# Residual rows added by features in the scaling, and one block's last steps placed earlier in the tail

## The edit

The residual of blocks 2 and 3 is no longer added by TensorE as rows of tokens. A copy of it by features is built on VectorE from the high and the low part of the feed-forward input, for block 2 in the loop and for block 3 in the tail, and VectorE adds it in the operation that scales the last projection. The matmuls against the identity that turned and added become transposes. In the tail, block 2's last projection stands behind tile 0 of block 3's second hidden layer (it was tile 1), its scaling ahead of the split of tile 1 (it was tile 2), its turn one place earlier in block 3's last projection, and half of its statistics between the two halves of block 3's last split.

```diff
@@ -307,6 +307,7 @@
         half_act = sem("last_tile_half_act")
         half_high = sem("last_tile_half_high")
         half_split = sem("last_tile_half_split")
+        last_features = sem("last_x_by_features")
         rest_hidden = sem("rest_hidden")
         rest_act = sem("rest_act")
         rest_high = sem("rest_high")
@@ -348,6 +349,8 @@
         pre_2 = h2_raw
         second_o = xT
         x1_last, yo_last = (probs[:, 0, i, :].rearrange("p (t c) -> p t c", t=TILES) for i in range(2))
+        xT_last = probs[:, 0, 2, :]
+        xT_rest = x1_of(NCH - 2).rearrange("p t c -> p (t c)")
         rest_hi, rest_lo = (parts[:, i].rearrange("p a (k q) -> p (a k) q", q=CH) for i in range(2))
         rest_stats = spread[:, 0:TILES * 6].rearrange("p (t s) -> p t s", t=TILES)
         rest_mv = spread[:, 32:32 + 2 * TILES].rearrange("p (t s) -> p t s", t=TILES)
@@ -788,10 +791,9 @@
             def rest_sum():
 
                 pe.wait_ge(last_act, 2 * HM)
-                pe.matmul(ps[:, REST_Y_BANK, :], ident[:], x1_of(NCH - 2).rearrange("p t c -> p (t c)"), start=True, stop=False)
                 pe.wait_ge(rest_yT, 1)
                 for i in range(TILES):
-                    mm = pe.matmul(ps[:, REST_Y_BANK, i * P:(i + 1) * P], yT[:, i * P:(i + 1) * P], ident[:], start=False, stop=(i == TILES - 1))
+                    mm = pe.transpose(ps[:, REST_Y_BANK, i * P:(i + 1) * P], yT[:, i * P:(i + 1) * P], ident[:])
                 mm.then_inc(rest_y, 1)
 
             def last_layer(done, bank0, layer, w_of, tiles, passes):
@@ -815,7 +817,7 @@
                                        stop=(k == HM - 1 and part == 1 and i == (passes > 2)))
                     if k == HM - 1 and part == 1:
                         mm.then_inc(done, 1)
-                        if layer == 1 and m == 1:
+                        if layer == 1 and m == 0:
                             rest_projection(passes)
 
             def residual(bank, rows):
@@ -841,11 +843,8 @@
                                                stop=(k == HM - 1 and part == 1 and i == (passes > 2)))
                             if k == HM - 1 and part == 1:
                                 mm.then_inc(last_ready, 1)
-                        if (k, part) == (1, 0):
+                        if (k, part) == (0, 1):
                             rest_sum()
-                        if (k, part) in ((1, 1), (2, 0)):
-                            pe.wait_ge(last_act, 2 * HM + k)
-                            residual(Y_BANK + k - 1, x1_last[:, (k - 1) * HT:k * HT, :])
 
             def last_chunk(passes):
                 c = NCH - 1
@@ -895,10 +894,11 @@
                 last_layer(last_hidden, HM, 1, lambda k, m: H2 + k * HID + m * P, HM, passes)
                 last_down(passes)
                 for hf in range(2):
+                    pe.wait_ge(last_act, 2 * HM + hf + 1)
                     pe.wait_ge(last_given, G_Y + hf + 1)
                     for i in range(HT):
                         at = (hf * HT + i) * P
-                        mm = pe.matmul(ps[:, Y_BANK + hf, i * P:(i + 1) * P], yT[:, at:at + P], ident[:], start=False, stop=(i == HT - 1))
+                        mm = pe.transpose(ps[:, Y_BANK + hf, i * P:(i + 1) * P], yT[:, at:at + P], ident[:])
                     mm.then_inc(last_ready, 1)
 
             leave = [None]
@@ -1141,6 +1141,7 @@
             for m in range(HM - 1):
                 last_gelu(1, m)
             act.wait_ge(last_act, 3 * HM - 1)
+            act.wait_ge(last_features, 1)
             nc.scalar.copy(last_tile(2, HM - 2)[0], act_o[:, (HM - 2) * CH:(HM - 1) * CH]).then_inc(last_high_act, 1)
             m = HM - 1
             act.wait_ge(last_hidden, 2 * HM)
@@ -1317,6 +1318,11 @@
                 dve.wait_ge(mix_free, base + n + 1)
                 dve.nop().then_inc(xs_ready, 1)
 
+            def rest_features():
+
+                dve.wait_ge(xs_ready, NCH - 1)
+                nc.vector.tensor_tensor(xT_rest, x_hi[:].bitcast(F32), x_lo[:].bitcast(F32), ALU.add)
+
             def pre_activation(base, m, c0, signal, gated=False):
 
                 n = mixed(base)
@@ -1385,6 +1391,8 @@
                     residual(base, cb, b)
                 if slot == of_chunk(X_SLOT, c):
                     split_x(base, cb)
+                    if b == NCH - 2:
+                        rest_features()
                 if slot in of_chunk(UP_SLOTS, c):
                     i = of_chunk(UP_SLOTS, c).index(slot)
                     pre_activation(base, i // 2, (C_S1, C_S2H)[i % 2], i % 2 == 1, gated=i % 2 == 1)
@@ -1578,13 +1586,17 @@
 
             def rest_scale():
                 dve.wait_ge(rest_down, 1)
-                nc.vector.tensor_scalar(yT, ps[:, REST_DOWN_BANK, :], col[:, C_W3:C_W3 + 1], None, ALU.mult).then_inc(rest_yT, 1)
+                nc.vector.scalar_tensor_tensor(out=yT, in0=ps[:, REST_DOWN_BANK, :], scalar=col[:, C_W3:C_W3 + 1], in1=xT_rest,
+                                               op0=ALU.mult, op1=ALU.add).then_inc(rest_yT, 1)
+
+            def rest_sums(tiles):
+                dve.wait_ge(rest_y, 1)
+                for i in tiles:
+                    ins = nc.vector.bn_stats(rest_stats[:, i, :], ps[:, REST_Y_BANK, i * P:(i + 1) * P])
+                return ins
 
             def rest_norm():
-                dve.wait_ge(rest_y, 1)
-                for i in range(TILES):
-                    ins = nc.vector.bn_stats(rest_stats[:, i, :], ps[:, REST_Y_BANK, i * P:(i + 1) * P])
-                link(ins, cb)
+                link(rest_sums(range(HT, TILES)), cb)
                 for i in range(TILES):
                     ins = nc.vector.bn_aggr(rest_mv[:, i, :], rest_stats[:, i, :])
                 link(ins, cb)
@@ -1654,21 +1666,27 @@
             rest_low(1)
             for layer in range(2):
                 for m in range(HM - layer):
+                    if layer == 1 and m == 1:
+                        rest_scale()
                     dve.wait_ge(last_act, HM * (layer + 1) + m + 1)
-                    if layer == 1 and m == 2:
-                        rest_scale()
                     last_split_tile(layer + 1, m)
                     if layer == 0 and m % 2 == 1:
                         rest_low(2 + m // 2)
+                if layer == 0:
+                    nc.vector.tensor_tensor(xT_last, x_hi[:].bitcast(F32), x_lo[:].bitcast(F32), ALU.add).then_inc(last_features, 1)
             hi, lo = last_tile(2, HM - 1)
             for hf in range(2):
                 dve.wait_ge(half_high, hf + 1)
                 nc.vector.tensor_tensor(half_of(lo, hf), act_o[:, (HM - 1) * CH + hf * HC:(HM - 1) * CH + (hf + 1) * HC],
                                         half_of(hi, hf).bitcast(F32), ALU.subtract).then_inc(half_split, 1)
+                if hf == 0:
+                    rest_sums(range(HT))
             rest_norm()
+            dve.wait_ge(last_features, 1)
             for hf in range(2):
                 dve.wait_ge(last_ready, R_DOWN + hf + 1)
-                nc.vector.tensor_scalar(half_of(yT, hf), ps[:, hf, 0:HC], col[:, C_W3:C_W3 + 1], None, ALU.mult).then_inc(last_given, 1)
+                nc.vector.scalar_tensor_tensor(out=half_of(yT, hf), in0=ps[:, hf, 0:HC], scalar=col[:, C_W3:C_W3 + 1],
+                                               in1=half_of(xT_last, hf), op0=ALU.mult, op1=ALU.add).then_inc(last_given, 1)
             rest_shift()
             for hf in range(2):
                 dve.wait_ge(last_ready, R_Y + hf + 1)
```

## What the kernel has to compute

```python
def _layernorm(x, axis=-1, eps=1e-05):
    m = jnp.mean(x, axis=axis, keepdims=True)
    v = jnp.var(x, axis=axis, keepdims=True)
    return (x - m) / jnp.sqrt(v + eps)
...
def _L0_ffn_ref(x, w1_w, w1_s, w2_w, w2_s, h1_w, h1_s, h2_w, h2_s, w3_w, w3_s):
    h = jax.nn.silu(_tlin(x, w1_w, w1_s)) * _tlin(x, w2_w, w2_s)
    h = jax.nn.gelu(_tlin(h, h1_w, h1_s), approximate=False)
    h = jax.nn.gelu(_tlin(h, h2_w, h2_s), approximate=False)
    return _tlin(h, w3_w, w3_s)
x = L0_attn_x
x = _layernorm(x + _L0_attn_ref(x, ...))
x = _layernorm(x + _L0_ffn_ref(x, ...))
return x
```

## Baseline

| what | value |
|---|---|
| time, median of 3 (lowest to highest) | 351.08 us (351.02 to 351.33) |
| the profiled execution: its time, its span | 351.63 us, 349.9 us |
| TensorE busy over the span | 330.7 us (95%) |
| ScalarE busy over the span | 302.9 us (87%) |
| VectorE busy over the span | 214.9 us (61%) |
| granted TensorE clock, 326.0 to 345.0 us | 1.00 in each of five stretches |
| TensorE busy, 338.0 to 342.6 us | 4.60 of 4.60 us |
| TensorE busy, 342.6 to 345.0 us | 1.25 of 2.40 us |

### One profiled run, no edit

The page is one execution under the profiler, slowest core; times in us unless marked ns, Lnnn a source line. Parts: engine busy times, 40 slices in busy tenths (PEclk is TensorE's granted clock), DMA queues, the critical chain, the costliest instruction groups (busy, mean ns, idle before and its releaser), DMA issues.

```text
span 349.9 us, 5700 instructions
## 1 busy us (share of the span) xinstructions
PE 330.7 (95%) x2093; PEld 135.6 (39%) x2093; DVE 214.9 (61%) x449; ACT 302.9 (87%) x360; POOL 29.9 (9%) x48
## 2 busy tenths in 40 slices
PE   8999999999899999998999999999999999999993
PEld 3432223222332354432332444434323543356782
DVE  2998988768437736312558447345477366187865
ACT  3799999899999988889999899998999899978241
POOL 5022211103010000000100000012000000020002
PEclk9999999999999999999999999999999999999998
DMA  6918936334503030021130300304030200010002
GB/s 201 342 68 310 291 141 215 134 107 173 176 2 107 4 107 0 22 87 56 53 89 19 107 3 2 107 1 139 0 109 25 83 0 3 0 31 2 0 2 63
DMA packets 14847, 29.56 MB, mean 84 GB/s; under 512 B 2704, under 2 KB 7200, under 8 KB 14816
## 3 DMA queue, kind: packets, MB, share of 16 engines
q1 hardware_dynamic: 11104, 17.02, 16.3%
q0 software_dynamic: 3280, 11.82, 9.4%
q10 hardware_dynamic: 432, 0.33, 0.3%
HBM read 17.65 MB, written 9.44 MB: 77 GB/s over the span
## 4 chain that ended last, share of the span: by engine, by line
issue 46%; PE 34%; ACT 8%; DVE 7%; DMA 3%; POOL 1%; ACTq 0%; POOLq 0%; DVEq 0%
PE ps L609 10%; ACT probs L1059 7%; PE ps L595 5%; PE ps L814 4%; PE ps L655 4%; PE ps L559 2%; DMA mean<-in_means 1%; PE ps L646 1%; PE ps L882 1%; PE ps L773 1%; DMA out_y<-rope 1%; POOL rs L528 1%; DVE ffn L1328 1%; PE ps L571 1%; DVE rope L1296 1%
## 5 line engine op out<-in xcount | busy, mean ns | idle before, releaser
L1059 ACT ACTIVATE probs<-ps 128x1024 f32<-128x1024 f32 x256 | 242.7, 1039 | 17.7 <-PE ps L595 16.3
L609 PE MATMUL ps<-probs,va 128*9 128x512 f32 x896 | 112.4, 594 | 3.1 <-ACT probs L1059 2.5
L595 PE MATMUL ps<-qa,ka 32*128 32x512 f32 x512 | 73.8, 494 | 2.7 <-ACT probs L1059 1.9
L595 PEld LDWEIGHTS ps<-qa,ka 32*128 32x128 f32 x512 | 30.3, 181 | 95.0 <-ACT probs L1059 53.0
L655 PE MATMUL ps<-g_hi,w_hi 128*128 128x512 f32 x88 | 37.3, 424 | 2.3 <-DVE ffn L1328 1.8
L1328 DVE TENSOR_SCALAR ffn<-ps,col 128x512 f32<-128x512 f32 x24 | 18.0, 750 | 31.8 <-PE ps L655 22.1
L655 PE MATMUL ps<-g_lo,w_hi 128*128 128x512 f32 x88 | 34.6, 393 | 0.0
L609 PEld LDWEIGHTS ps<-probs,va 128*9 128x9 f32 x896 | 15.8, 89 | 47.8 <-issue 26.2
L528 POOL TENSOR_TENSOR rs<-ve,mhalf 128x4 f32<-128x4 f32 x5 | 5.1, 1019 | 215.1 <-DVE ve L1291 215.1
L655 PEld LDWEIGHTS ps<-g_hi,w_hi 128*128 128x128 f32 x88 | 16.5, 187 | 16.3 <-issue 7.0
L1265 DVE STREAM_TRANSPOSE o_tok<-ps 128x512 f32<-128x512 f32 x15 | 10.7, 714 | 15.6 <-PE ps L609 15.6
(11 more groups left out here) (181 smaller groups left out, 370.8 us busy)
## 6 DMA issues: line engine op xcount, KB each, us to landing
ka<-k_scr SPq DMA_DIRECT2D x56, 128.0 KB, 2.7
k_scr<-parts POOLq DMA_DIRECT2D x8, 512.0 KB, 4.0
q_scr<-parts POOLq DMA_DIRECT2D x8, 512.0 KB, 4.4
qa<-q_scr SPq DMA_DIRECT2D x56, 64.0 KB, 2.3
va<-v_all SPq DMA_DIRECT2D x14, 144.0 KB, 2.1
ffn<-in_h POOLq DMA_DIRECT2D x1, 1024.0 KB, 9.1
h_raw<-in_h POOLq DMA_DIRECT2D x1, 1024.0 KB, 8.7
xT<-in_x_t SPq DMA_DIRECT2D x3, 256.0 KB, 6.2
```

The source lines that it names most:

```text
L595: mm = pe.matmul(s_tile(u)[:, i, :], ka[rows, slot, kt * P:(kt + 1) * P], qa[rows, slot, :], start=True, stop=not shifted)
L609: mm = pe.matmul(ps[32 * h:32 * h + VW, O_BANK, :], v, probs[:, step % 4, h, :], start=(kt == 0), stop=(kt == KT - 1))
L1059: nc.scalar.activation(probs[:, step % 4, 2 * pair:2 * pair + 2, :], s_tile(u), ACT.Exp).then_inc(exp_done, 1)
```

## Timing with the edit

The kernel needs nearly the same time, 0.24% more.

With the change the kernel takes 352.02 us (median of 22, 351.32 to 354.25); the kernel before took 351.22 us in the same runs. The ratio is 1.0024, with a 95% interval of 1.0013 to 1.0035. The forecast was 350.4 us.

The account below looks back on a forecast made before the run. TensorE bounds the tail until block 3's last split, then VectorE and GpSimd with block 2's normalisation. Block 3's statistics start 0.66 us earlier and nothing later changes, giving 350.4 us, with a range of 350.0 to 350.8 us.

Parts of the forecast that it names:

- From there to the end nothing changes: Tail, from block 3's statistics (near 343.25 us) to the end: the 0.66 us gained there was to carry through unchanged.
- The gain in the tail: Tail: block 3's statistics were to start near 343.25 instead of 343.91 us, 0.66 us earlier.
- The two statistics set between the halves of the split: VectorE, block 3's last low split: two of block 2's four statistics run before its second half, delaying it about 0.1 us.
- VectorE's short operation behind GpSimd's inverse root: Block 2's normalisation: the 0.15 us operation follows GpSimd at the same distance, ending near 343.23 instead of 343.56 us.
- The way named to the slower side: Loop addition or tile 1's later GELU and split delays TensorE: 351.9 us; slower by over 0.2% had chance 0.08.
- TensorE's release of 1.72 us: TensorE, 338.0 to 342.6 us: removes block 2's residual (0.86 us) and block 3's two halves (0.43 us each).
- GpSimd's 1.01 us: Block 2's normalisation: GpSimd's work follows the remaining two statistics, which end some 0.33 us earlier, at the same distance.

## Afterwards

### Why the prediction was wrong

**The main cause.** The change took 25 instructions out of TensorE's program (14 multiplications and 14 weight loads, less three added waits), so its last branch, the jump to the end of the program, stands 25 instructions earlier. The engine's code comes in packets of 16 KB, and the one that had come near 340 us, ahead of the branch, no longer did. The branch's target was not fetched ahead: the branch took 3447 instead of 437 ns, and the code fetch behind it, 1.22 us on one DMA engine, fell on the last store. One engine's share of the store came last, 1.2 us behind the others. With 26 instructions put in at the program's start, by cutting its warming matmuls finer at no cost there, the changed kernel takes 350.39 us instead of 352.02; with 4 put in it takes 351.98. The arithmetic's gain is real, and the fetch took more than all of it.

**The step that failed** is "From there to the end nothing changes", said of the way from block 3's statistics to the end. The prediction followed the matmuls and the vector operations and took the stores' landing as fixed. The wait for the last store grew from 1.4 to 2.8 us. The code fetches were in the trace of before: a 16 KB packet near 340 us and one in the microsecond from 344 us, before the stores, and a branch of 437 ns.

**The gain in the tail: the direction held, the size did not.** The forecast was 0.66 us, for block 3's statistics. From the first matmul of block 3's feed-forward part to VectorE's last operation the profile shows 0.93 us (1.20 less the 0.27 that the tail began earlier). Three terms were mis-sized. The two statistics set between the halves of the split were to delay its second half by 0.1 us; they did not: it began 23.45 us behind that matmul in the kernel before (340.32 less 316.87) and 23.47 after (340.07 less 316.60). VectorE's short operation behind GpSimd's inverse root (0.15 us) started 0.12 us behind GpSimd's end in the kernel before (343.41 for 343.29), where the second half of the scaling stood in its way (until 343.50), and 0.02 us behind it after the change (342.63 for 342.61). And block 3's statistics start 0.08 us behind that operation's start (342.71 for 342.63), not behind its end. Each of the three is worth about 0.1 us, and together they make up the 0.27 us by which the gain was forecast too small. With the fetch out of the way the whole change is worth 1.02 us (350.39 against 351.41 in the same runs).

**The time forecast, 350.4 us, is close to that of the kernel with the fetch out of the way, but for another sum**: a smaller gain (0.66 us) taken from a lower time of before (351.08 us). That the two agree is luck.

**The way named to the slower side did not happen.** It was that the addition in the loop, or the later GELU and split of tile 1, hold up a step that TensorE waits for. The second half of the last split came at the same distance behind the first matmul of block 3's feed-forward part (23.45 and 23.47 us), and that matmul came no later (316.60 for 316.87 us). The loss arose behind the last arithmetic instead.

**TensorE's release of 1.72 us**, the matmuls that added the residual rows, came as foreseen, and so did the limit: the split's second half, then block 2's statistics and GpSimd's 1.01 us, carry the chain of waits. These are its lines after the change (start, us, what):

```profile
340.09 0.41 DVE g_lo L1680
340.49 0.42 DVE r L1595 x2
...
341.60 1.02 POOL r L554
...
342.63 0.17 DVE r L1608
342.80 0.42 DVE stats L1616 x2
```

Two rules of the Trainium skill bear on the code fetch. The Trainium skill's page "Runtime: NRT & Kernel Launch", section "Instruction fetch mechanics", says that code comes in blocks of 16 KiB (256 instructions), each fetched while the one before runs, over a DMA queue of the engine's own, and that a taken branch to a block not yet there waits for a DMA fetch. The trace agrees: packets of 16 KB on the instruction queue, and a branch of 437 or 3447 ns. The Trainium skill's page "DMA: Bandwidth & Descriptors", section "Why a DMA increments its semaphore by 16 and not by 1", says that a transfer is spread over up to 16 engines that finish independently and counts as landed when all have. The trace agrees: all of the last store but 17 packets, one engine's share, was through by 347.65 us, that share ended near 348.9, and SyncE waited for it.

**What stays open.** The branch's target is fetched ahead with the branch at its old place or one instruction behind it, and not with it 21 or 25 instructions earlier; why, and where the limit lies, was not sought. How the executions of the changed kernel come to differ (eighteen of 22 took 351.32 to 352.31 us, four 353.57 to 354.25) was not traced either; that the fetch meets the store at differing points could account for the first spread, and is only argued. With TensorE held back before its last branch by some 1.1 us, six of twelve executions took 350.25 to 350.53 us and six 351.34 to 352.60; what parts the two groups is open as well.

### What to carry to other kernels

A change that adds or removes instructions on an engine can move its branches against the points at which its code is fetched, and the end of the kernel can pay for it, as here: look at the branch's duration, at the instruction queue's packets and at the landing of the last stores in both traces before crediting or blaming the arithmetic. Where the last work ends earlier and the span doesn't, read what the last wait was for. A change of a few tenths of a per cent should be timed again with the code shifted by some instructions at a place where that costs nothing, before it is kept or dropped.

### What was not expected of the hardware

- A code fetch of 16 KB held one DMA engine for 1.22 us, and 17 packets of the last store, a sixteenth of it, went out only behind it; the store's data were otherwise through in about 0.6 us.
- Making an engine leave later made the kernel faster in half of its executions: with TensorE held until block 2's first normalised rows were written (its last branch at 343.6 instead of 342.5 us), six of twelve took 350.25 to 350.53 us, where the changed kernel took 351.32 at the least.
- TensorE's branch to code that wasn't fetched ahead took 3.3 to 3.4 us in four kernels, against 0.44 us in the three where it was.
- 25 empty instructions that each raise a semaphore delayed TensorE's first matmul by 3.44 us, 0.14 us apiece.
